# Gather addresses of the next group worked out behind the sums, and an earlier register load, in a graph network on one core

### Which function is being tuned?

```python
# message layers, three times with the same weights
msg = silu(concat([h[src], h[dst], edge_attr]) @ W1e + b1e) @ W2e + b2e
agg = segment_sum(msg, dst) / max(deg, 1)
h = h + mlp(concat([h, agg]))
...
# relational layers, three with weights of their own, relu between them
seg = edge_type * n_nodes + dst
agg = segment_sum(x[src], seg) / max(count(seg), 1)
x = x @ root + b + einsum('rni,rio->no', agg, W)
```

### Which lines change?

`rows_of` takes the snaps and builds the table rows of all 8 tiles. Called with `ahead`, it also has TensorE work out the addresses of all of them at once (`lower_ap`): 16 for the sources and, in a message layer, one for the destination. A stage calls it for the next group after its last sums, and hands the rows to the next stage. Each loop round begins without such rows, so the stage with u = 0 takes its snaps at its own start and works out each address at its product, as before. In the message layers the register load of the next group moves from behind the sums to between the transposes and the sums; in the relational layers it stays after the fourth tile.

```diff
--- before.py
+++ after.py
@@ -925,18 +925,32 @@
                     else:
                         pe.wait_ge(hots_loaded[u], 16 * (QUADS * (l - 1) + 1) + 16 * i)
 
-                def gather_tile(g, u, j, off, dst_off, l=l):
+                def rows_of(u, ahead, l=l):
+
+                    off = [pe.snap(r, min_val=0, max_val=SPAN * ROWW * (NS - 1)) for r in tile_regs[u % 2]]
+                    rows = [(table_flat[:, bass.ds(o, K3)], table_next[:, bass.ds(o, K3)]) for o in off]
+                    dst_rows = None
+                    if l < LAYERS:
+                        dst_off = pe.snap(dst_reg[u % 2], min_val=0, max_val=ROWW * (NB - 1) + K3)
+                        dst_rows = table_flat[:, bass.ds(dst_off, K3)]
+                    if ahead:
+                        for pair in rows:
+                            for ap in pair:
+                                pe.lower_ap(ap)
+                        if l < LAYERS:
+                            pe.lower_ap(dst_rows)
+                    return rows, dst_rows
+
+                def gather_tile(g, u, j, rows, dst_rows, l=l):
                     n = l * NG + g
                     if j % 4 == 0:
                         pe.wait_ge(gat_read, done(2 * (n - 1) + j // 4))
                     at = gat[:, 256 * j:256 * j + K3]
                     tile = slice(j * P, (j + 1) * P)
-                    pe.matmul(at, ohT[u][:, 0, tile], table_flat[:, bass.ds(off[j], K3)], start=True, stop=False)
-                    ins = pe.matmul(at, ohT[u][:, 1, tile], table_next[:, bass.ds(off[j], K3)],
-                                    start=False, stop=l >= LAYERS)
+                    pe.matmul(at, ohT[u][:, 0, tile], rows[j][0], start=True, stop=False)
+                    ins = pe.matmul(at, ohT[u][:, 1, tile], rows[j][1], start=False, stop=l >= LAYERS)
                     if l < LAYERS:
-                        ins = pe.matmul(at, ohT[u][:, 2, tile], table_flat[:, bass.ds(dst_off, K3)],
-                                        start=False, stop=True)
+                        ins = pe.matmul(at, ohT[u][:, 2, tile], dst_rows, start=False, stop=True)
                     if j % 4 == 3:
                         ins.then_inc(gathered, 1)
 
@@ -979,43 +993,43 @@
                     if j == GT - 1:
                         ins.then_inc(summed, 1)
 
-                def stage(g, u, i, l=l):
+                def stage(g, u, i, at=None, last=False, l=l):
 
                     known = isinstance(g, int)
                     gathers = not known or g < NG
-                    off, dst_off = [], None
+                    rows, dst_rows = None, None
                     if gathers:
-                        off = [pe.snap(r, min_val=0, max_val=SPAN * ROWW * (NS - 1)) for r in tile_regs[u % 2]]
-                        if l < LAYERS:
-                            dst_off = pe.snap(dst_reg[u % 2], min_val=0, max_val=ROWW * (NB - 1) + K3)
+                        rows, dst_rows = at if at else rows_of(u, False)
                         gather_ready(g, u, i)
                     if l < LAYERS:
                         if gathers:
                             for j in range(GT):
-                                gather_tile(g, u, j, off, dst_off)
+                                gather_tile(g, u, j, rows, dst_rows)
                             turn_dst_hots(g, u)
+                            load_places(g + 1, u + 1)
                         if not known or g >= LAG:
                             sum_messages(g - LAG, (u + 4 - LAG) % 4)
-                        if gathers:
-                            load_places(g + 1, u + 1)
                     else:
                         adds = not known or g >= 2
                         for j in range(GT):
                             if gathers:
-                                gather_tile(g, u, j, off, dst_off)
+                                gather_tile(g, u, j, rows, dst_rows)
                             if adds:
                                 if j == 0:
                                     sums_ready(g - 2, (u + 2) % 4)
                                 sums_half(g - 2, (u + 2) % 4, j)
                             if j == 3 and gathers:
                                 load_places(g + 1, u + 1)
+                    return rows_of(u + 1, True) if gathers and not last else None
 
                 load_places(0, 0)
+                at = None
                 for g in range(4):
-                    stage(g, g, 0)
+                    at = stage(g, g, 0, at, last=g == 3)
                 with pe.Fori(1, QUADS) as i:
+                    at = None
                     for u in range(4):
-                        stage(4 * i + u, u, i)
+                        at = stage(4 * i + u, u, i, at, last=u == 3)
                 for g in range(NG, NG + (LAG if l < LAYERS else 2)):
                     stage(g, g % 4, QUADS)
 
```

### What did one profiled run look like?

How to read it: one execution, slowest core, us unless ns; L and a number is a source line. 1 busy time by engine, 2 the same in 40 slices (tenths; PEclk the granted TensorE clock), 3 DMA queues, 4 the chain that set the end, 5 groups by cost and what they waited for, 6 DMA issues and landing times.

```text
span 5862.9 us, 173813 instructions
## 1 busy us (share of the span) xinstructions
PE 4725.5 (81%) x47638; PEld 4058.5 (69%) x47639; DVE 3972.5 (68%) x9658; ACT 2755.2 (47%) x4407; POOL 3395.9 (58%) x4499
## 2 busy tenths in 40 slices
PE   2666666660577777888888888899999999999998
PEld 2444444440466665777767777699998999999997
DVE  6444444440589997777767777688875888578885
ACT  1111111112456665677757777555554555455553
POOL 0777777770367775455535555366653666446663
PEclk9755555555799999999999999899998999899997
DMA  8111111117899997777757777244432444234441
GB/s 327 29 29 29 29 29 29 29 28 244 272 312 333 334 334 245 248 264 266 264 176 265 263 265 265 92 133 133 132 120 83 132 132 133 93 109 133 132 133 58
DMA packets 358467, 975.41 MB, mean 166 GB/s; under 512 B 71168, under 2 KB 83796, under 8 KB 358411
## 3 DMA queue, kind: packets, MB, share of 16 engines
q1 hardware_dynamic: 317352, 946.00, 48.9%
q0 software_dynamic: 38400, 28.13, 2.7%
q10 hardware_dynamic: 2658, 0.51, 0.0%
HBM read 774.54 MB, written 199.06 MB: 166 GB/s over the span
## 4 chain that ended last, share of the span: by engine, by line
PE 56%; POOL 15%; issue 10%; DMA 9%; DVE 7%; another core or an unknown queue 2%; ACT 1%; DVEq 0%; POOLq 0%; SPq 0%; ACTq 0%
PE sums L977 21%; POOL recs L517 14%; PE gat L934 10%; PE gat L935 10%; DMA arena<-rows_d 5%; PE gat L938 4%; PE sums L968 4%; DMA arena<-recs 3%; PE sums L948 2%; DMA recs<-arena 2%; DVE arena L1341 1%; PE gat L1060 1%; DVE arena L1316 1%; DVE arena L1337 1%
## 5 line engine op out<-in xcount | busy, mean ns | idle before, releaser
L934 PE MATMUL gat<-table,arena 128*128 x7680 | 1913.4, 249 | 370.8 <-DVE arena L1341 186.7
L935 PE MATMUL gat<-table,arena 128*128 x7680 | 1916.7, 250 | 0.0
L977 PE MATMUL sums<-arena 128*128 128x192 bf16 x15360 | 1887.2, 246 | 0.0
L1357 DVE TENSOR_SCALAR arena<-iota_s,meta_t 128x512 bf16<-128x512 int16 x3840 | 1523.0, 469 | 363.2 <-PE sums L977 363.2
L977 PEld LDWEIGHTS sums<-arena 128*128 128x128 bf16 x15360 | 1325.3, 98 | 0.1
L517 POOL DMA_INDIRECT recs<-arena x800 | 949.8, 1187 | 377.4 <-issue 374.9
L721 ACT CAST arena<-gat 128x768 bf16<-128x768 f32 x960 | 767.0, 799 | 809.3 <-PE gat L935 809.3
L934 PEld LDWEIGHTS gat<-table,arena 128*128 128x128 bf16 x7680 | 747.7, 97 | 548.3 <-issue 482.1
L938 PE MATMUL gat<-table,arena 128*128 x3840 | 959.9, 250 | 0.0
L540 POOL TENSOR_TENSOR arena<-arena 128x512 bf16<-128x512 f32 x480 | 532.6, 1110 | 726.3 <-ACT arena L707 726.0
L1341 DVE TENSOR_TENSOR arena<-arena,gat 128x256 f32<-128x256 f32 x1920 | 812.0, 423 | 65.8
(11 more groups left out here) (184 smaller groups left out, 6228.6 us busy)
## 6 DMA issues: line engine op xcount, KB each, us to landing
arena<-hots_d SPq DMA_DIRECT2D x320, 768.0 KB, 4.5
arena<-hots_d SPq DMA_DIRECT2D x480, 512.0 KB, 3.5
arena<-recs SPq DMA_DIRECT2D x640, 272.0 KB, 3.9
hots_d<-arena SPq DMA_DIRECT2D x160, 768.0 KB, 8.1
arena<-rows_d SPq DMA_DIRECT2D x160, 512.0 KB, 6.9
recs<-arena SPq DMA_DIRECT2D x1, 43520.0 KB, 119.4
recs<-arena POOLq DMA_INDIRECT x800, 2.9
arena<-in_edge_attr_dram SPq DMA_DIRECT2D x100, 62.5 KB
```

The costliest lines, as they stand in the source:

```text
L934: pe.matmul(at, ohT[u][:, 0, tile], table_flat[:, bass.ds(off[j], K3)], start=True, stop=False)
L935: ins = pe.matmul(at, ohT[u][:, 1, tile], table_next[:, bass.ds(off[j], K3)], start=False, stop=l >= LAYERS)
L977: ins = pe.matmul(accp[s][:, 256 * r:256 * r + K3], oh4[u][:, t, r * P:(r + 1) * P], gb[u][:, t, :], start=t == 0, stop=t == GT - 1)
L1357: ins = dve.tensor_scalar(oh4[u][:, j, :], iota_s[:], meta_t[:, bass.ds(GT * g + j, 1), PT - HID], None, ALU.is_equal)
```

### What were the times without the change?

| what | value |
|---|---|
| time, median of 3 runs | 5867.24 us (5863.42 to 5867.33) |
| span of the profiled execution | 5862.9 us |
| PE busy | 4725.5 us (81%), 47638 matmuls |
| DVE busy | 3972.5 us (68%) |
| POOL busy | 3395.9 us (58%) |
| ACT busy | 2755.2 us (47%) |
| chain that ended last, by engine | PE 56%, POOL 15%, issue 10%, DMA 9%, DVE 7% |
| first gather product (L934), 7680 of them | 370.8 us idle before it, 186.7 of that ended by DVE L1341 |

### Did it help?

Faster: a run takes 0.53% less time than it did.

The kernel after takes 5832.88 us (median of 4 runs, 5830.11 to 5835.59) where the kernel before takes 5867.28 us: ratio 0.9947, 95% interval 0.9933 to 0.9961.

The account below looks back on a forecast made before the run. TensorE's instruction stream was taken to bound message layers 1 and 2, its matrix work (PE busy) the relational layers. Message layers +100 us and relational layers +145 us on 5867 us gave 6112 us, predicted as 6110 us, range 5860 to 6420.

Parts of the forecast that it names:

- the length of the block: Behind the sums: 16 or 17 addresses in one block of about 1.7 us; 0.9 to 1.2 us show per message group.
- The 0.1 us that the forecast read from the distance of weight loads: Message-layer gather: each address estimated at 0.1 us, from weight loads following after 0.13 us with a new address, 0.01 us without.
- The message groups: Message layers 1 and 2: net loss of 0.4 us in each of 240 affected groups, +100 us.
- 0.25 us for the gather: Message layers 1 and 2: the gather gives back some 0.25 us a group once addresses leave the products.
- The load, credited with up to 0.5 us a group: Message layers 1 and 2: the earlier register load gives back up to 0.5 us a group.
- The relational layers, put at +145 us: Relational layers: 0.4 us of the block shows in each of 360 groups, +145 us.
- a lead of 1.2 us: Relational layers: TensorE's stream assumed far enough ahead to cover 1.2 of the block's 1.6 us.
- Message layer 0, put at zero: Message layer 0: often waits for VectorE, so its change was counted as zero.
- The rival that was named: Message layers: queue hides the block, issue gaps go, gather at matrix pace; 0.5 us for 240 groups, 5750 us; faster given 0.14.

### Why was the prediction wrong?

**What failed: the length of the block.** The forecast was 6110 us, 245 us slower, on the grounds that the change removes no address and puts 16 or 17 of them into one block of about 1.7 us behind the sums. The addresses are all still worked out, but not in 17 instructions. With no matmul between them, neighbouring register operations are packed, and a message group takes 8 register instructions where it took 18, a relational group 8 where it took 17; the profile's instruction count falls from 173813 to 166973, which is exactly 360 x 19. The trace has the block at 1.15 to 1.20 us. With each address kept in an instruction of its own the block is 1.99 us long and the kernel takes 6309.6 us; with two addresses in each the block is 1.33 us and the kernel takes 5882.6 us, against 5832.9 us for the kernel after. The 0.1 us that the forecast read from the distance of weight loads, 0.13 us against 0.01 us, was near: instructions with one address start 0.104 us apart. It was a price for an instruction, and was multiplied by addresses. The message groups were also put at the upper end of the forecast's own terms: 0.9 to 1.2 us of the block, less 0.5 us for the load and 0.25 us for the gather, is 0.15 to 0.45 us, and it took 0.4. In the kernel after 0.5 to 0.63 us of the block show there.

**The main cause of the gain.** Before the change TensorE's instruction stream sets the pace of message layers 1 and 2, and with addresses between the products a gather takes 2.28 us. Packed and worked out ahead, ten register instructions fewer in a group, the addresses leave the gather, which then takes 1.99 us, and the stream gets far enough ahead to hide the register load in three of four stages. A round of four groups falls from 16.13 to 15.50 us and the two layers from 655 to 632 us each: 46.9 us. Each part is needed. Without packing the same change is 7.6% slower than the kernel before instead of 0.5% faster; with the load left behind the sums it is 1.4% slower; the load moved alone changes nothing.

**The load, credited with up to 0.5 us a group.** Wrong as a credit by itself. With the load moved alone the kernel took 5862.4 us, ratio 1.0003 (0.9993 to 1.0012): its gap moved from behind the sums to in front of them, because it begins with a lead of 0.31 us and takes 0.85 us. But the load's place decides whether the block pays. With the block ahead and the load left behind the sums the kernel took 5944.7 us, 112 us more than with both. When the gather's products find their addresses ready, the stream gets ahead; in three of four stages the load begins with a lead of 1.07 us and hides behind queued transposes and products. The Trainium skill says in "Perfetto Trace Analysis", section "Sequencer Loop", that engine instructions are pushed into a queue, and that control instructions start executing in ucode. The trace agrees: in those three stages the first sum starts 0.45 us after the first transpose, with the load between them and no gap.

**The relational layers, put at +145 us.** They lost 11.8 us. The forecast assumed a lead of 1.2 us against a block of 1.6 us, so that 0.4 us would show. The lead was near: the block begins 1.38 us before the last sum queued ahead of it starts, and 1.30 us behind the stage u = 0. With every address in its own instruction the block is 1.88 us long, each of these groups lost 0.67 us, and the three layers 243 us. Packed it is 1.15 us and fits: it costs nothing behind the stages u = 1 and 2, and 0.07 us behind the stage u = 0. So here too the block's length failed, and not the lead.

**Message layer 0, put at zero.** It lost 4.5 us of 795, with little weight in the sum; its cause stays open.

**The rival that was named** for the other side, 5750 us, had all issue gaps go because the queue hides the whole block. That is not what happened: in message layers 1 and 2 the block begins 0.56 to 0.69 us before the last sum starts, which does not hide 1.15 us, and 159 us of gaps of the stream remain (155 us before). The stage u = 0 grew from 4.05 to 4.93 us: it still takes its own addresses between its products, so its load comes with a lead of 0.31 us and shows, and the block for the next group stands behind the sums where the load stood. The gather did reach matrix pace in three of four stages, as that rival had it, but the direction came out on that side by another mechanism, fewer instructions.

### What carries over to other kernels?

Where a stream of many small matmuls with dynamic addresses starts late for no visible reason, count the register instructions between them, in the built program and in the profile's rows by source line, and not in the source. Address work gathered in one place may be packed into half the instructions. Such a block pays only if it fits into what the stream is ahead, so keep other slow register work, a load or a loop's return, out of its neighbourhood. Moving one of the two alone gave nothing or cost 1.4% here; try them together before judging either.

### What did the runs show of the hardware?

Register instructions of TensorE that stand side by side start 0.104 us apart with one address each (two or three register operations), 0.123 us apart with two addresses (five operations) and 0.133 us apart with six operations. So packing the same operations shortened a block from 1.99 to between 1.15 and 1.20 us, about 0.08 us for each instruction saved, and message layers 1 and 2 paid the same 0.08 us where nothing hid it. A load of 9 registers takes 0.85 us of the stream and shows as such in the stage u = 0 of message layer 1 (1.30 us from transposes to sums, where 0.45 us is the distance without a gap). A wait on a semaphore that was reached long ago cost nothing that the two runs with such waits could tell from the price of the instructions.

In the relational layers the stream was 1.38 us ahead when the block began. A block of 1.15 us showed nothing behind the stages u = 1 and 2, one of 1.19 us (an instruction more) showed 0.01 us, and one of 1.88 us cost 0.67 us a group: the lead has an edge, and cost appears from there on nearly in full. What bounds the lead is not shown.
